# Ranks from one index and one constant, and a last scan group that carries the second layer's first rows

### What does this kernel compute?

```python
x = L0_attn_u                                              # (1, 2048, 256), float32
x = x + 0.5 * ffn(layernorm(x), ...)
x = x + scan(layernorm(x), ...)
x = x + 0.5 * ffn(layernorm(x), ...)

def ffn(x, W_q, keys, down_embed, up_embed, gate_w, up_w, down_w):
    queries = (x @ W_q).reshape(2, n, 64)
    routing = einsum('tnd,tdk->tnk', queries, keys)        # 2 sets of 64 keys
    scores2, idx2 = top_k(routing, 8)
    all_scores = (sx[:, :, None] + sy[:, None, :]).reshape(n, 64)
    all_idx = (ix[:, :, None] * 64 + iy[:, None, :]).reshape(n, 64)
    scores, pk = top_k(all_scores, 8)
    indices = take_along_axis(all_idx, pk)                 # into 512 experts, clamped
    ew = silu(einsum('nh,nkh->nk', x, down_embed[indices])) * softmax(scores)
    return silu(x @ gate_w) * (x @ up_w) @ down_w + einsum('nk,nkh->nh', ew, up_embed[indices])

def scan(u, W_in, conv_w, conv_b, dt_bias, A_log, D, norm_w, W_out):
    z, xBC, dt = split(u @ W_in.T)
    xBC = silu(conv(xBC));  dt = softplus(dt + dt_bias)
    y = ssd_scan(x * dt, -exp(A_log) * dt, B, C) + D * x   # x, B, C from xBC
    return rmsnorm(y * silu(z), norm_w) @ W_out.T
```

### What does the change do?

The ranks of the second index are formed by sixteen operations of 64 elements for each two tiles, each with one index per token and one constant, where two operations of 1,024 elements stood. The last scan group is written out in each engine's list: it holds the second layer's first two blocks of normalized rows, their transposes and queries and the first unit's products, one joint chain of factors at its start, and no update of the state for its last tile. Normalized rows of the third and fourth blocks move ahead of the second layer's list. The low half of the gate's weights is formed by VectorE in place of GpSimd. The list of ScalarE moves its copies of the transposes and queries into helper functions, which are as before but for the banks.

```diff
-        SPLITS_A = [("win", win, "p"), ("wdt", wdt, "p"), ("wz", wz, "p")]
+        SPLITS_A = [("win", win, "p"), ("wdt", wdt, "p"), ("wz", wz, "v")]
...
-        NBANK = (6, 2, 6, 6)
-        QBANK = (4, 5, 6, 6)
+        NBANK = ((6, 2, 6, 6), (0, 0, 6, 6))
+        QBANK = ((4, 5, 6, 6), (5, 7, 6, 6))
...
                     g = part - 6
                     eq = equal[:, :, :].rearrange("p g (j b) -> p g j b", b=TOPK)
                     ch.wait()
-                    ch.do(v.tensor_tensor(eq, iota[:, :].unsqueeze(1).unsqueeze(3).to_broadcast([P, 2, NKEY, TOPK]),
-                                          ixyf[:, 1, g:g + 2, :].unsqueeze(2).to_broadcast([P, 2, NKEY, TOPK]), ALU.is_equal))
-                    ch.wait()
-                    ch.do(v.tensor_tensor(eq, eq, rankw[:, :].unsqueeze(1).unsqueeze(1).to_broadcast([P, 2, NKEY, TOPK]), ALU.mult))
+                    for h in range(2):
+                        for r in range(TOPK):
+                            ch.do(v.tensor_scalar(eq[:, h, :, r], iota[:, :], ixyf[:, 1, g + h, r:r + 1], float(TOPK - r),
+                                                  ALU.is_equal, ALU.mult))
                     ch.wait()
                     ch.do(v.tensor_reduce(ranky[:, g:g + 2, :], eq, AX.X, ALU.add))
                 else:
...
                 elif u == START + 2:
                     conv(0, 0, 3, None, True)
+                    split_lo(dve, v, "v", SPLITS_A[2:], len(SPLITS) + 2)
...
                     split_lo(dve, v, "v", SPLITS[:1], 0)
                     constants()
-                transposed_lo(S, 0)
-                transposed_lo(S, 1)
-                if L == 0:
+                    transposed_lo(L, 0)
+                    transposed_lo(L, 1)
                     for n in (2, 3):
                         first_sums(n)
-                factors("odd")
-
-                step(0, 0, S)
-                dve.wait_ge(S["hps"], nth(KD))
-                normalized(NORDER[2] * GT, xn[:, 0, :, :], GT, S["xn"])
-                step(1, 0, S)
-                dve.wait_ge(S["hps"], nth(2 * KD))
-                normalized(NORDER[3] * GT, xn[:, 1, :, :], GT, S["xn"])
+                    factors("odd")
+                    step(0, 0, S)
+                    dve.wait_ge(S["hps"], nth(KD))
+                    normalized(NORDER[2] * GT, xn[:, 0, :, :], GT, S["xn"])
+                    step(1, 0, S)
+                    dve.wait_ge(S["hps"], nth(2 * KD))
+                    normalized(NORDER[3] * GT, xn[:, 1, :, :], GT, S["xn"])
+                if L == 1:
+                    transposed_lo(L, 2)
                 routing(0, S, 0)
-                transposed_lo(S, 2)
+                if L == 0:
+                    transposed_lo(L, 2)
                 routing(0, S, 1)
                 step(2, 0, S)
...
+            FIRST = TILES - GT
+
+            def joint(step, q):
+
+                if step == 0:
+                    for t in range(FIRST):
+                        last = ch.do(v.bn_aggr(mv[:, t, :], stats[:, t, :]))
+                    return last
+                if step == 1:
+                    ch.do(v.tensor_scalar(varc[:, 0, FIRST:FIRST + AG], ss[:, q, :], 1.0 / DI, RMS_EPS, ALU.mult, ALU.add))
+                    return ch.do(v.tensor_scalar(varc[:, 0, 0:FIRST], mv[:, 0:FIRST, 1], LN_EPS, None, ALU.add))
+                if step < FACTOR - 1:
+                    return rsqrt(step - 2, 0, varc[:, 0, 0:FIRST + AG], varc[:, 0, TILES:TILES + FIRST + AG], 1.0)
+                return ch.do(v.tensor_copy(rstd[:, 0:FIRST], varc[:, 0, TILES:TILES + FIRST]))
+
+            def residual(b, between=None, inv=varc[:, 1, AG:2 * AG]):
...
+            def last_group(b, q):
+
+                k, S1 = b * AG + 1, ffn_s[1]
+                dve.wait_ge(S["ss"], nth(b * AG))
+                first = Steps(joint, FACTOR, 1 - q)
+                ch.wait()
+                while first.n < FACTOR // 2:
+                    first()
+                scan_in(k)
+                while first.n < FACTOR:
+                    first()
+                ch.wait()
+                dve.wait_ge(S["xc"], nth(GROUPS * (CONVC + 1)))
+                dve.wait_ge(S["ydps"], nth(b * AG))
+                normalized(NORDER[0] * GT, xn[:, 0, :, :], GT, S1["xn"])
+                from_before(k, b, q, 0)
+                weights_of(k, 0)
+                scan_in(k + 1)
+                state_of(k)
+                normalized(NORDER[1] * GT, xn[:, 1, :, :], GT, S1["xn"])
+                transposed_lo(1, 0)
+                residual(b - 1, None, varc[:, 0, TILES + FIRST:TILES + FIRST + AG])
+                weights_of(k + 1, 1)
+                gated(k, q, 0)
+                transposed_lo(1, 1)
+                from_before(k + 1, b, q, 1)
+                gated(k + 1, q, 1)
+                dve.wait_ge(S1["hps"], nth(KD))
+                normalized(NORDER[2] * GT, xn[:, 0, :, :], GT, S1["xn"])
+                dve.wait_ge(S["ss"], nth(TILES))
+                norm = Steps(variance, RSQRT + 1, q)
+                ch.wait()
+                while norm.n < norm.count:
+                    norm()
+                ch.wait()
+                step(0, 0, S1)
+                residual(b)
+                step(1, 0, S1)
+                factors("rest")
+                dve.wait_ge(S1["hps"], nth(2 * KD))
+                normalized(NORDER[3] * GT, xn[:, 1, :, :], GT, S1["xn"])
...
-            group(GROUPS - 1, 1, False, True)
-            dve.wait_ge(S["ss"], nth(TILES))
-            norm = Steps(variance, RSQRT + 1, 1)
-            ch.wait()
-            start(1, norm)
-            while norm.n < norm.count:
-                norm()
-            ch.wait()
-            residual(GROUPS - 1)
+            last_group(GROUPS - 1, 1)
...
+            def last_group(b, q):
+                k = b * AG + 1
+                tokens(k)
+                output(k - 1, b - 1, 1)
+                tokens(k + 1)
+                transposed_hi(1, 0)
+                exponents(k + 1, 1)
+                gate(b, q, 1)
+                transposed_hi(1, 1)
+                squares(k, q, 0)
+                gated_t(k)
+                query(1, 0)
+                output(k, b, 0)
+                squares(k + 1, q, 1)
+                query(1, 1)
+                step(0, 0, ffn_s[1])
+                gated_t(k + 1)
+                output(k + 1, b, 1)
...
-            def inputs(k, b, q, g):
+            def inputs(k, b, q, g, last=False):
 
                 pool.wait_ge(S["xt"], nth(k))
                 pool.wait_ge(S["ydps"], nth(k - 2))
                 gp.tensor_tensor(hb(xdt[:, g, :]), hb(xtok[:, :]), per_head(dt[:, q, g, :]), ALU.mult).then_inc(S["xdt"], 1)
+                if last:
+                    return
                 pool.wait_ge(S["xdt"], nth(k))
                 pool.wait_ge(S["decays"], nth(b + 1))
...
+            def first_rows(L, n):
+                S = ffn_s[L]
+                pe.wait_ge(S["xn"], nth((n + 1) * GT))
+                for k in range(KD):
+                    if n >= 2:
+                        pe.wait_ge(S["rtok"], nth(1))
+                        pe.wait_ge(S["q"], nth(2 * n))
+                    transposes([(cols(bank[NBANK[L][n] + k], g), cols(xn[:, n % 2, g, :], k)) for g in range(GT)])\
+                        .then_inc(S["hps"], 1)
+
+            def first_query(L, n):
+                S = ffn_s[L]
+                pe.wait_ge(S["hl"], nth(n * KD + KD))
+                mm(bank[QBANK[L][n]][:, :], [p for k in range(KD) for p in split3(
+                    lambda w: wq[:, w, k, :], lambda w: hT[:, NORDER[n], w, k, :])]).then_inc(S["qps"], 1)
...
                     pe.wait_ge(in_k, 16)
                 pe.wait_ge(S["q"], nth(4))
                 token_scores(0, S, True)
+                if L == 1:
+                    pe.wait_ge(att_s["o"], nth(TILES))
                 products(1, 0, S, True)
                 products(2, 0, S, True)
                 if L == 0:
...
+            def last_group(b, q):
+                k, S1 = b * AG + 1, ffn_s[1]
+                tokens(k, b, q, 0)
+                pe.wait_ge(S["decays"], nth(b + 1))
+                output(k - 1)
+                from_before(k, q, 0)
+                tokens(k + 1, b, q, 1)
+                to_after(k)
+                pe.wait_ge(S["conv"], nth(GROUPS * CONVC))
+                first_rows(1, 0)
+                decay_sums(k + 1, 1)
+                within(k, q, 0)
+                pe.wait_ge(S1["hl"], nth(KD))
+                first_rows(1, 1)
+                from_before(k + 1, q, 1)
+                gated_t(k, 0)
+                pe.wait_ge(S["lx"], nth(2 * TILES))
+                first_query(1, 0)
+                within(k + 1, q, 1)
+                output(k)
+                pe.wait_ge(S["bt"], nth(TILES))
+                first_query(1, 1)
+                products(0, 0, S1, True)
+                gated_t(k + 1, 1)
+                output(k + 1)
```

(143 more changed lines are left out.)

94 lines of the change are left out of this document (33 added, 61 removed).

### What did one profiled run look like?

The page is one execution under the profiler, slowest core; times in us unless marked ns, Lnnn a source line. Parts: engine busy times, 40 slices in busy tenths (PEclk is TensorE's granted clock), DMA queues, the critical chain, the costliest instruction groups (busy, mean ns, idle before and its releaser), DMA issues.

```text
span 688.5 us, 11429 instructions
## 1 busy us (share of the span) xinstructions
PE 632.9 (92%) x3756; PEld 530.4 (77%) x3756; DVE 511.7 (74%) x1430; ACT 319.6 (46%) x577; POOL 306.8 (45%) x240
## 2 busy tenths in 40 slices
PE   0998899999997998999999999986988999999997
PEld 0777788988986976677686776845877889889887
DVE  3999877779896439687786877869799586586652
ACT  3653523524534436665466655653554435335322
POOL 1488674556624444333433344340153643644542
PEclk9999999999998999999999999999999999999999
DMA  9200200000000000000000000000000000000000
GB/s 337 90 2 1 69 2 1 1 1 1 1 0 1 1 1 0 1 1 2 0 0 0 0 0 0 0 1 0 1 1 1 0 31 0 30 0 0 30 1 31
DMA packets 6968, 11.12 MB, mean 16 GB/s; under 512 B 1040, under 2 KB 5904, under 8 KB 6544
## 3 DMA queue, kind: packets, MB, share of 16 engines
q1 hardware_dynamic: 6928, 10.63, 4.4%
HBM read 8.53 MB, written 2.10 MB: 15 GB/s over the span
## 4 chain that ended last, share of the span: by engine, by line
PE 59%; DVE 27%; issue 8%; ACT 2%; POOL 1%; SPq 1%; DVEq 0%; POOLq 0%; ACTq 0%
PE bank L1440 38%; PE bank L1585 16%; DVE work L813 5%; PE bank L1446 4%; DVE x L885 2%; DVE work L492 1%; DVE equal L586 1%; DVE work L610 1%; DVE work L855 1%; DVE equal L594 1%; DVE workr L720 1%; DVE work L598 1%; DVE work L588 1%; DVE equal L583 1%; DVE stats L503 1%
## 5 line engine op out<-in xcount | busy, mean ns | idle before, releaser
L1300 POOL TENSOR_TENSOR workr<-work,workr 128x512 fp32r<-128x512 f32 x64 | 102.3, 1599 | 163.4 <-ACT workr L995 163.3
L1585 PEld LDWEIGHTS bank<-wd,workr 128*128 128x128 f32 x768 | 102.6, 195 | 5.0
L1585 PE MATMUL bank<-wd,workr 128*128 128x256 f32 x768 | 104.6, 287 | 0.0
L1440 PE MATMUL bank<-workr,wg 128*128 128x512 f32 (+1 forms) x384 | 101.0, 398 | 1.1 <-DVE work L610 0.8
L1440 PE MATMUL bank<-workr,wu 128*128 128x512 f32 (+1 forms) x384 | 98.3, 391 | 0.0
L995 ACT ACTIVATE workr<-work 128x512 fp32r<-128x512 f32 x64 | 40.4, 630 | 105.1 <-PE bank L1585 61.5
L1446 PE MATMUL bank<-cst,work 128*128 128x128 f32 (+1 forms) x368 | 57.6, 281 | 32.2 <-DVE work L492 18.4
L1440 PEld LDWEIGHTS bank<-workr,wu 128*128 128x128 f32 x384 | 72.8, 190 | 15.6
L610 DVE SCALAR_TENSOR_TENSOR work<-work,bank 128x512 f32<-128x512 f32 x64 | 43.7, 683 | 52.0 <-PE bank L1440 23.1
L1446 PEld LDWEIGHTS bank<-cst,work 128*128 128x128 f32 (+1 forms) x368 | 43.2, 146 | 47.9 <-issue 30.6
L1440 PEld LDWEIGHTS bank<-workr,wg 128*128 128x128 f32 x384 | 69.1, 191 | 13.3 <-DVE work L610 1.2
(11 more groups left out here) (151 smaller groups left out, 1145.8 us busy)
## 6 DMA issues: line engine op xcount, KB each, us to landing
x<-in_u SPq DMA_DIRECT2D x4, 512.0 KB, 6.6
out<-x SPq DMA_DIRECT2D x3, 512.0 KB, 3.0
work<-in_wg SPq DMA_DIRECT2D x1, 1024.0 KB, 5.6
staged<-in_wu SPq DMA_DIRECT2D x1, 1024.0 KB, 7.7
staged<-in_wd SPq DMA_DIRECT2D x1, 1024.0 KB, 12.5
work<-in_win SPq DMA_DIRECT2D x1, 640.0 KB, 3.6
work<-in_de SPq DMA_DIRECT2D x1, 512.0 KB, 11.0
work<-in_ue SPq DMA_DIRECT2D x1, 512.0 KB, 11.7
```

Of the source, the lines that this page charges most:

```text
L1300: gp.tensor_tensor(gus[:, LO, n % 2, :], gu[:, n % 2, :], gus[:, HI, n % 2, :].bitcast(fp32), ALU.subtract)\
L1440: last = nc.tensor.matmul(out, lhsT, rhs, start=n == 0, stop=n == len(pairs) - 1)
L1585: last = nc.tensor.matmul(o, lhsT, rhs, start=u % NU == 0 and m == 0 and g % 2 == 0, stop=u == NU - 1 and m == 2, skip_group_check=True)
```

### What were the times without the change?

| | kernel before |
|---|---|
| median of 3 runs | 690.45 us (688.75 to 692.9) |
| profiled execution, its own time | 690.26 us |
| its span in the trace | 688.5 us |
| TensorE matmuls, busy | 632.9 us (92%) |
| VectorE, busy | 511.7 us (74%) |
| ScalarE, busy | 319.6 us (46%) |
| GpSimd, busy | 306.8 us (45%) |
| chain that ended last, TensorE's share | 59% |
| chain that ended last, VectorE's share | 27% |

### What happened to the run time?

Slower: a run takes 0.94% more time than it did.

The changed kernel takes 698.17 us, the median of 7 runs (695.53 to 699.68), against 691.23 us for the kernel before in 7 runs on the same chip (688.75 to 693.17). The ratio is 1.0094 with a 95% interval of 1.0065 to 1.0122: it is slower by about 7 us. 681 us were forecast.

A forecast was written before the change was run, and what follows sets the result against it. TensorE was taken to bound the kernel, busy 92% of the span. From 690.5 us, 8 for the last group and 1.5 for the ranks came off, giving 681 us, with 8 chances in 10 for 676.5 to 686.5.

The forecast's parts named there:

- TensorE bounds the kernel: Whole kernel: TensorE is busy 92% of the span, idle between scan and second layer only while it waits.
- only where TensorE waits for the expert weights: Cheaper ranks count only at these waits, 3.0 us in the second layer and a like wait in the first.
- the ranks are hidden elsewhere: Away from the two pairs of tiles ahead of each expert-weight wait, the ranks' time was taken not to count.
- the price of the ranks: Routing: 0.34 us per 256-element operation gives about 0.13 us for 64, 2.1 us for sixteen, saving about 1 us per pair.
- A gain of 1.5 us: Ranks ahead of both layers' expert-weight waits, two pairs of tiles each: 1.5 us saved in all.
- the last group: Last scan group: second-layer work fills TensorE's idles and the unread state update goes; TensorE leaves about 8 us earlier.
- about 1 us of new waiting: Rewritten last scan group: new TensorE waiting expected, with TensorE still leaving about 8 us earlier.
- Three of the old waits: Last scan group: TensorE's idles of 1.38, 1.66 and 2.92 us were to be filled with second-layer work.
- the eight: Last scan group: TensorE idles of 6.75 us plus two shorter ones at its start, about 8 us.
- The chain of factors: Last group's start: VectorE's some 17 dependent steps, about 3.4 us, while TensorE does the tokens and previous output.
- The way in which it said that the time could end on the other side: VectorE's serial list reaches routing no earlier, the weights wait grows by the group's gain; near 690 us; within 0.5%: 0.10.
- The gate weights: Low half moved from GpSimd to VectorE: counted as nothing.

### Why was the prediction wrong?

The main cause of the loss is the sixteen small rank operations. Put into the kernel before by themselves they took it from 691.74 to 701.33 us, and the changed kernel with the two old operations in their place takes 687.65 us against 698.17. The ranks cost 9.6 to 10.5 us; the rest of the change gives about 4.

The prediction said that TensorE bounds the kernel, that a change of VectorE's work counts only where TensorE waits for the expert weights, and that the ranks are hidden elsewhere. The first two stood in part: TensorE's waits for these weights grew from 2.80 to 5.58 us in the first layer and from 3.00 to 3.47 us in the second, though there the token scores came 1.8 us earlier behind the group's start. The last did not. With the new ranks alone the profiled execution is 12.6 us longer: 4.1 and 1.6 us on the way to the two weights, 2.0 us ahead of the first transposes, where the inputs arrive later, 2.2 us up to the wait for the convolution at the end of the first layer, which grew from 3.48 to 4.89 us, and 3.0 us in the scan; the end is 0.3 us shorter.

The step that failed first is the price of the ranks: "hence about 0.13 us for 64 and 2.1 us for sixteen", taken from four normalizations of 256 elements in 1.38 us. It was too low by itself: where no GpSimd operation ran, sixteen took 2.72 us, 0.16 us from one start to the next, against 2.45 us for the two old operations undisturbed. And in those rows of the kernel before GpSimd was idle, while mostly it is not where the ranks run. A small operation waits for the GpSimd operation under way, and while GpSimd goes on, about one gets through for each of GpSimd's. Sixteen took 5.51 and 5.44 us in the first layer's first block, 4.45 and 3.76 us in the second's, about 3.8 us mostly elsewhere. The two old ones, with their own wait, took 2.88, 3.45, 3.20 and 3.44 us in the same four places. A gain of 1.5 us was forecast and a loss of about 10 came.

That the cause is the waiting and not the number of operations is shown by a form of the ranks that reads 63 keys in three rows with gaps: as many operations and as long a stride, GpSimd as busy, but none over 357 ns where the others reached 1,409, and 688.39 us for the whole kernel. The old operations met GpSimd too, but two long ones can wait only twice for it; only the second ever did, in 4 of 16 cases. While they ran GpSimd waited: its subtractions took 1,599 ns on the mean with them, 1,368 ns with the small ones and 1,361 ns with the 63-key form. The trace before held this sign, a mean of 1,418 ns and a 1.95 us operation beside 1,216 ns for the same shape; it was read as a length.

The second step that failed is the last group: "I expect about 1 us of new waiting, so TensorE leaves the stretch about 8 us earlier". Three of the old waits, 5.96 us, went as forecast. The other three of the eight, two at the group's start and the one of 0.79 us, stayed with 0.88, 0.39 and 0.69 us. New ones of 1.85 and 1.12 us came ahead of the new transposes and the decay sums, and the granted clock of the stretch was 0.90 where it had been 1.00, so the passage shortened by 1.8 us (35.17 to 33.34). At full clock, with the rewritten group alone in the kernel before, it took 30.96 us. The chain of factors, priced at 3.4 us, took 5.8 us from its first operation to the copy of the factors, two of its operations 0.90 us each beside GpSimd. The first of VectorE's normalizations for the transposes then took 2.09 us under two GpSimd operations in a row, and four took 3.05 us, as against 1.37 us a little later. With GpSimd held back until they are done, and the old ranks, the passage took 29.8 us at full clock and the kernel 684.49 us: the direction was right, and of its hidden costs the waiting for GpSimd is shown, the fall of the clock only seen.

Part of the gain is also handed on: with the group alone, TensorE reaches the token scores 4.2 us sooner after the group's start, but takes 2.4 us longer from there to the first weights, with waits of 1.43, 2.62 and 1.69 us for VectorE. The prediction had this for the ranks but not for the group's own 8 us. The way in which it said that the time could end on the other side, VectorE's list reaching routing no earlier, was this in part, but it priced that at no gain, not at a loss.

The gate weights were counted as nothing; with GpSimd relieved of them, and the old ranks, the wait for the convolution fell from 3.48 to 1.74 us, and the kernels with and without that move stand at 687.65 and 689.71 us. In the changed kernel the new ranks took most of it back, and this wait is 3.15 us.

Two stretches are left open. The inputs arrive about 2 us later in each of three profiled kernels with many small rank operations, the 63-key form too, than in four with the two old ones. And the scan's groups ahead of the last are 1.0 us longer than before in the changed kernel and 3.0 us longer with the new ranks alone, which touch nothing in them: from 31 us behind that stretch's start the granted clock is 0.94 over 53 us with the new ranks alone, and 1.00 over 51 us at the same place before. Why was not tried for either.

### What carries over to other kernels?

Price a VectorE operation in the company it will have: look in the trace for rows of the same shape that are longer where GpSimd works, and take the longer ones. Price a row of small ones by the gap from start to start at their own size: at 64 elements it was 0.16 us here, half of the 0.32 us at 256 elements and not a quarter. Cutting one long operation into many short ones takes away the protection that the long one had, since each short one can be made to wait for a whole operation of the other engine. Where short ones are needed, move them into GpSimd's pauses, hold GpSimd back, or give them a form that doesn't contend.

### What did the hardware show that was not expected?

A VectorE operation of 14 elements or 12, 170 ns alone, took 900 ns beside GpSimd in the last group of the changed kernel, and ended within 0.03 us of the GpSimd operation under way. VectorE's timeline:

```profile
461.17 0.90 DVE L446 SCALAR_TENSOR_TENSOR rs<-rs 128x14 f32<-128x14 f32 x1
...
462.31 0.90 DVE L894 COPY rstd<-varc 128x12 f32<-128x12 f32 x1
```

The layout of the operands alone decided whether a rank operation waited: 63 elements in three rows with a gap never did, though a single one took 323 ns in place of 281. And TensorE's waits ahead of the new transposes and the decay sums were followed by different clocks. With 1.56 and 1.65 us in the kernel with the 63-key ranks it kept full clock, and the decay sums took 1.96 us; with 1.56 and 0.94 us in the kernel with the two old rank operations the granted clock was 0.50 from 459.20 us on, and the same sums took 3.75 us. So the two levels, 1.2 and 2.4 GHz, are a term of the sum after waits as short as that, and it looks like a chance one: executions of the latter kernel took 684.65 and 684.94 us at a mean granted clock of 0.990 and 687.65 to 689.10 us at 0.982 to 0.988. Whether it is this place that differs between them is not shown.
